# Output projection and context product in one block of a decoder layer, with score biases from keys of two batches

## What was changed

`project_out` and `project_context` become one block, `project_out_and_context`. In the last batch the context and chunk 0 of `wkv` are split between the tiles, into buffers that lie where the first batch's `attended` was; chunk 1 is split in halves after the last tile's product. The last two tiles are stored by the sync engine's queue. A score bias now takes keys of two batches as its weights, 128 columns of `kvT` as they lie, so that there are 16 such matmuls in place of 32, and those of one head follow the product of the next head. The copies by GpSimd are gone. The buffers of the later stages are laid out earlier, and the semaphores are cleared ahead of the block. In `cross_attend` one semaphore stands for two loads of `wf`.

```diff
+def project_out_and_context(nc, c, attended, w_raw, x, bo, x1, x1_bo, ctxT, wkv, bkvT, bqT, ct, w_first, w_ring, kvT, qbias, acc, x_first, wqT, wq_raw, wq_loaded):
...
+        kv_ps = ctx.enter_context(nc.psum_tensor("kv_ps", [P, 2, BANK], F32))
+        qb_ps = ctx.enter_context(nc.psum_tensor("qb_ps", [P, B // 2, XH], F32))
...
+        chunk = lambda rows: rows.rearrange("p g l -> p (g l)").rearrange("p (k n) -> p k n", k=KD)
+        CG = KD * CW // L
+        bo_b, ctx_raw = w_raw[:, 0, :], chunk(w_raw[:, 1:3])
+        bias, bq = w_raw[:, 7, 0:2 * XKV], w_raw[:, 7, 2 * XKV:2 * XKV + XH]
+        of_wo = lambda k: chunk(w_raw[:, k:k + 2])
+        of_batch = lambda b, half: chunk(attended[:, b * NKV + half * CG:b * NKV + (half + 1) * CG])
+        wkv_raw = [of_wo(3), of_wo(5), of_batch(0, 0), of_batch(0, 1), of_wo(1), of_wo(3), of_batch(LAST, 0), of_batch(LAST, 1)]
+        HALF = KD // 2
+        LOADS = {0: (0, 32), 1: (0, 32), 2: (1, 32), 3: (1, 32), 4: (2, 16), 5: (3, 16), 6: (4, 32), 7: (4, 32)}
+        wkv_part = lambda part, i: w_ring[part][:, (i - 1) % WS] if i else w_first[part][:]
+        half_of = lambda a, half: a[:, half * HALF:(half + 1) * HALF]
 
...
-            chunks = list(zip(wkv_raw, range(NCH)))
-            sp.dma_start(ctx_raw, ctxT.rearrange("(k p) n -> p k n", p=P)).then_inc(wkv_loaded, 16)
-            load_wkv(chunks[NCH - 2:])
+            sp.dma_start(bias, bkvT).then_inc(b_loaded, 16)
+            sp.dma_start(bq, bqT).then_inc(b_loaded, 16)
+            sp.dma_start(ctx_raw, ctxT.rearrange("(k p) n -> p k n", p=P)).then_inc(ctx_loaded, 16)
+            load_wkv(0)
+            load_wkv(1)
             for b in range(1, B):
                 load(b, 0)
                 load(b, 1)
-                sp.wait_ge(o_split[1], 2 * b)
-                load_wkv(chunks[2 * b - 2:2 * b])
+                if b == 1:
+                    sp.wait_ge(o_split[1], 2)
+                    load_wkv(2)
+                    load_wkv(3)
                 load(b, 2)
                 load(b, 3)
-            sp.wait_ge(wkv_loaded, 16 * (NCH + 1))
+            sp.wait_ge(ct_split, 1)
+            load_wkv(4)
+            sp.wait_ge(wkv_split, 1)
+            load_wkv(5)
+            sp.wait_ge(o_split[1], 2 * B)
+            load_wkv(6)
+            load_wkv(7)
+            for s in range(2):
+                sp.wait_ge(finished[s], 2 * B)
+                sp.dma_start(x1[(NT - 2 + s) * P:(NT - 1 + s) * P, :], z[:, s]).then_inc(stored[s], 16)
+                sp.wait_ge(biased[s], 2 * B)
+                sp.dma_start(x1_bo[(NT - 2 + s) * P:(NT - 1 + s) * P, :], x_in[:, s]).then_inc(bo_stored[s], 16)
+            sp.dma_start(wq_raw[:], wqT[0:2 * XD, :].rearrange("(h p) n -> p h n", p=P)).then_inc(wq_loaded, 16)
+            for s in range(2):
+                sp.wait_ge(stored[s], 16 * NT // 2 + 16)
+                sp.wait_ge(bo_stored[s], 16 * NT // 2 + 16)
+            sp.wait_ge(kv_summed, CH)
+            sp.wait_ge(wkv_split, 5)
+            for j in range(HT // 2):
+                sp.dma_start(acc[:, 2 * j:2 * j + 2], x1[2 * j * P:(2 * j + 2) * P, :].rearrange("(t p) n -> p t n", p=P)).then_inc(x_first[j], 16)
...
+            def project(h):
+                i = h // CH
+                pe.wait_ge(wkv_split, i + 1 + (i > 1))
+                if h >= 2:
+                    pe.wait_ge(kv_copied, h - 1)
+                for k in range(KD):
+                    if h == CH and k == HALF:
+                        pe.wait_ge(wkv_split, 3)
+                    for n, (hw, hc) in enumerate(SPLIT3):
+                        last = nc.tensor.matmul(kv_ps[:, h % 2, 0:NB], wkv_part(hw, i)[:, k, h % CH * XD:(h % CH + 1) * XD], ct[hc][:, k, :],
+                                                start=(k == 0 and n == 0), stop=(k == KD - 1 and n == 2))
+                last.then_inc(kv_summed, 1)
+
+            def score_bias(h):
+                pe.wait_ge(kv_copied, h + 1)
+                for pair in range(B // 2):
+                    last = nc.tensor.matmul(qb_ps[:, pair, h * XG:(h + 1) * XG], kvT[:, h, pair * P:(pair + 1) * P],
+                                            bq[:, h * XG:(h + 1) * XG], start=True, stop=True)
+                last.then_inc(qb_summed, 1)
+
+            pe.wait_ge(ct_split, 1)
+            pe.wait_ge(b_loaded, 32)
+            for h in range(2 * XKV):
+                project(h)
+                if 1 <= h <= XKV:
+                    score_bias(h - 1)
...
+            def wkv_high(i):
+                act.wait_ge(wkv_loaded[LOADS[i][0]], LOADS[i][1])
+                if i > WS:
+                    act.wait_ge(kv_summed, CH * (i - WS + 1))
+                nc.scalar.copy(wkv_part(0, i), wkv_raw[i]).then_inc(wkv_hi, 1)
+
+            def copy_kv(h):
+                act.wait_ge(kv_summed, h + 1)
+                nc.scalar.activation(kvT[:, h, :], kv_ps[:, h % 2, 0:NB], ACT.Identity, bias=bias[:, h:h + 1]).then_inc(kv_copied, 1)
+
             for k in range(KD):
                 nc.scalar.copy(w[0][:, k, :], w_raw[:, k, :]).then_inc(w_hi, 1)
-            with act.Fori(0, B) as b:
+            with act.Fori(0, LAST) as b:
                 for tt in range(TPB):
-                    s = tt % 2
-                    act.wait_ge(measured, 2 * TPB * b + 2 * tt + 2)
-                    nc.scalar.activation(std[:, s], agg[:, s, 1:2], ACT.Sqrt, bias=c.eps[:]).then_inc(rooted, 1)
-                    act.wait_ge(finished[s], 2 * b + tt // 2 + 1)
-                    act.dma_start(x1[bass.ds(b * L + tt * P, P), :], z[:, s]).then_inc(stored[s], 16)
-                    act.wait_ge(biased[s], 2 * b + tt // 2 + 1)
-                    act.dma_start(x1_bo[bass.ds(b * L + tt * P, P), :], x_in[:, s]).then_inc(bo_stored[s], 16)
+                    root(b, tt)
+                    store(b, tt)
+            root(LAST, 0)
+            store(LAST, 0)
+            act.wait_ge(o_split[1], 2 * LAST)
+            act.wait_ge(ctx_loaded, 16)
+            nc.scalar.copy(ct[0][:], ctx_raw).then_inc(ct_hi, 1)
+            root(LAST, 1)
+            store(LAST, 1)
+            wkv_high(0)
+            root(LAST, 2)
             for s in range(2):
-                act.wait_ge(stored[s], 16 * NT // 2 + 16)
-                act.wait_ge(bo_stored[s], 16 * NT // 2 + 16)
+                act.wait_ge(summed[s], 2 * B + CR)
+            for half in range(2):
+                nc.scalar.copy(half_of(wkv_part(0, 1), half), half_of(wkv_raw[1], half)).then_inc(wkv_hi, 1)
+            act.wait_ge(b_loaded, 32)
+            copy_kv(0)
+            wkv_high(2)
+            copy_kv(1)
+            root(LAST, 3)
+            for h in range(2, 2 * XKV):
+                copy_kv(h)
+                if h % CH == 0 and h // CH + 2 < NCH:
+                    wkv_high(h // CH + 2)
+                if h == XKV + 2:
+                    act.wait_ge(qb_summed, XKV)
+                    for hh in range(2):
+                        for b2 in range(2):
+                            nc.scalar.mul(qbias[hh * XL:(hh + 1) * XL, b2:B:2, :], qb_ps[b2 * XL:(b2 + 1) * XL, :, hh:XH:2], XA_SCALE).then_inc(qb_copied, 1)
...
+            def wkv_low(i):
+                dve.wait_ge(wkv_hi, i + 1 + (i > 1))
+                nc.vector.tensor_tensor(wkv_part(1, i), wkv_raw[i], wkv_part(0, i), ALU.subtract).then_inc(wkv_split, 1)
...
+            tile(LAST, 0)
+            dve.wait_ge(ct_hi, 1)
+            nc.vector.tensor_tensor(ct[1][:], ctx_raw, ct[0][:], ALU.subtract).then_inc(ct_split, 1)
+            tile(LAST, 1)
+            wkv_low(0)
+            tile(LAST, 2)
+            add_rows(LAST, 3)
+            for half in range(2):
+                dve.wait_ge(wkv_hi, 2 + half)
+                nc.vector.tensor_tensor(half_of(wkv_part(1, 1), half), half_of(wkv_raw[1], half), half_of(wkv_part(0, 1), half), ALU.subtract).then_inc(wkv_split, 1)
+            measure(LAST, 3)
+            wkv_low(2)
+            normalise(LAST, 3)
+            for i in range(3, NCH):
+                wkv_low(i)
...
-            for h in range(XKV + XKV // 2):
-                project(h)
-            pe.wait_ge(doubled, 2)
-            pe.wait_ge(b_loaded, 32)
-            for b in range(B):
-                for h in range(XKV):
-
-                    last = nc.tensor.matmul(qb_ps[:, b, h * XG:(h + 1) * XG],
-                                            k_twice[:, h * B + b].rearrange("p r m -> p (r m)"),
-                                            bq[:, h * XG:(h + 1) * XG], start=True, stop=True)
-            last.then_inc(qb_summed, 1)
-            for h in range(XKV + XKV // 2, 2 * XKV):
-                project(h)
...
-            pool.wait_ge(copied, XKV)
-            for r in range(2):
-                nc.gpsimd.tensor_copy(k_twice[:, :, r, :], kvT[:, 0:XKV, :].rearrange("p h (b m) -> p (h b) m", b=B)).then_inc(doubled, 1)
...
-        wf_loaded, wf_hi = [sem(f"wf_loaded{i}") for i in range(KD)], sem("wf_hi")
```

(189 more changed lines are left out.)

## The computation

```python
# x: (4, 512, 1024), ctx: (4, 64, 1024)
x = layernorm(x + attention(x) @ Wo_self)
q = (x @ Wq + bq).reshape(B, L, 8, 4, 128)
k, v = split(ctx @ Wkv + bkv, 2, axis=-1)       # 8 heads of 128 each
attn = softmax(einsum('blkgd,bmkd->bkglm', q, k) / sqrt(128))
x = layernorm(x + einsum('bkglm,bmkd->blkgd', attn, v) @ Wo + bo)
x = layernorm(x + feed_forward(x))
```

## The kernel as it stood

| what | value |
|---|---|
| median of 3 runs | 2330.93 us |
| the profiled execution's own time | 2330.84 us |
| its span | 2329.1 us |
| TensorE matmul (PE) busy | 2229.4 us, 96% |
| TensorE weight load (PEld) busy | 1900.8 us, 82% |
| VectorE (DVE) busy | 1668.5 us, 72% |
| ScalarE (ACT) busy | 1103.5 us, 47% |
| GpSimd (POOL) busy | 981.1 us, 42% |
| mean granted TensorE clock | 0.981 of full |

### Profiler output for the unedited kernel

The page is one execution under the profiler, slowest core; times in us unless marked ns, Lnnn a source line. Parts: engine busy times, 40 slices in busy tenths (PEclk is TensorE's granted clock), DMA queues, the critical chain, the costliest instruction groups (busy, mean ns, idle before and its releaser), DMA issues. The chain is left out here.

```text
span 2329.1 us, 39647 instructions
## 1 busy us (share of the span) xinstructions
PE 2229.4 (96%) x12498; PEld 1900.8 (82%) x12498; DVE 1668.5 (72%) x2977; ACT 1103.5 (47%) x2457; POOL 981.1 (42%) x1109
## 2 busy tenths in 40 slices
PE   8999799999999799789999999999999999979997
PEld 7888688888888688787888888877888888869997
DVE  5765499999999544437777777777777777756665
ACT  4212199999999100334343344444434433334342
POOL 4564188888888666112222222212222222232221
PEclk9999899999999899889999999999999999999998
DMA  5443345444444355332221212253222211131111
GB/s 189 153 131 101 106 131 147 113 109 108 109 110 99 133 212 207 147 109 73 72 72 54 72 54 72 90 177 131 71 72 72 72 59 67 56 117 72 63 64 54
DMA packets 134042, 240.07 MB, mean 103 GB/s; under 512 B 50177, under 2 KB 59393, under 8 KB 133985
## 3 DMA queue, kind: packets, MB, share of 16 engines
q1 hardware_dynamic: 127072, 214.17, 29.6%
q10 hardware_dynamic: 6912, 25.17, 2.7%
HBM read 165.87 MB, written 52.43 MB: 94 GB/s over the span
## 5 line engine op out<-in xcount | busy, mean ns | idle before, releaser
L1286 DVE TENSOR_TENSOR acc<-o_ps,acc 128x512 f32<-128x512 f32 x512 | 343.7, 688 | 106.6 <-PE o_ps L1125 99.0
L631 POOL TENSOR_TENSOR probs<-probs,share 128x128 f32<-128x128 f32 (+3 forms) x520 | 359.9, 723 | 78.5 <-DVE share L600 78.5
L1363 POOL TENSOR_TENSOR xp<-xp,xshare 128x512 f32<-128x512 f32 x64 | 66.8, 1044 | 637.0 <-DVE xshare L1275 637.0
L1196 ACT CAST uh<-gu_ps 64x512 fp32r<-64x512 f32 x256 | 148.6, 580 | 305.5 <-PE gu_ps L1085 302.3
L550 ACT ACTIVATE probs<-sc,low 128x128 f32<-128x128 f32 (+3 forms) x524 | 291.4, 602 | 0.0
L1261 DVE TENSOR_TENSOR ul<-gu_ps,uh 64x512 fp32r<-64x512 f32 x256 | 176.3, 689 | 86.2 <-ACT uh L1196 84.5
L604 DVE TENSOR_TENSOR pTl<-tp,pTh 128x512 fp32r<-128x512 f32 (+1 forms) x258 | 210.6, 816 | 6.5 <-ACT pTh L555 1.1
L1125 PE MATMUL o_ps<-uh,xpTh 128*128 128x512 f32 x512 | 207.6, 406 | 4.0 <-DVE acc L1286 3.6
L1095 PE MATMUL s_ps<-x1Th,gh 128*128 128x512 f32 x512 | 208.7, 408 | 1.5 <-DVE x1Tl L1292 0.9
L1356 POOL TENSOR_TENSOR xwol<-xwo_raw,xwoh 128x512 fp32r<-128x512 f32 x128 | 161.6, 1296 | 111.9 <-ACT xwoh L1190 111.9
L1095 PE MATMUL s_ps<-x1Tl,gh 128*128 128x512 f32 x512 | 203.1, 397 | 0.0
(11 more groups left out here) (210 smaller groups left out, 5530.2 us busy)
## 6 DMA issues: line engine op xcount, KB each, us to landing
wq_raw<-in_wqT_dram SPq DMA_DIRECT2D x32, 1024.0 KB, 4.9
xwo_raw<-in_xa_wo_dram SPq DMA_DIRECT2D x32, 1024.0 KB, 4.9
qT<-qs SPq DMA_DIRECT2D x396, 64.0 KB, 1.8
x_raw<-in_xT_dram SPq DMA_DIRECT2D x32, 256.0 KB, 3.1
qs<-qk_hi SPq DMA_DIRECT2D x32, 256.0 KB, 2.0
qs<-qk_lo SPq DMA_DIRECT2D x32, 256.0 KB, 2.0
rest<-both SPq DMA_DIRECT2D x64, 128.0 KB, 2.2
attended<-both SPq DMA_DIRECT2D x64, 128.0 KB, 2.3
```

The lines of the kernel that those rows point to most:

```text
L631: nc.gpsimd.tensor_tensor(s, s, share[:, j, q:q + 1].to_broadcast([P, PW[q]]), ALU.mult).then_inc(shared, 1)
L1286: nc.vector.tensor_tensor(a, o_ps[j][:], a, ALU.add).then_inc(added[j], 1)
```

## Measured

Faster: a run takes 1.0% less time than it did.

The changed kernel takes 2306.22 us, the median of 4 runs (2305.59 to 2307.16), against 2330.63 us of the kernel before (2330.21 to 2331.21, 4 runs). That is 24.4 us less, a ratio of 0.9895 with a 95% interval of 0.9878 to 0.9913. The profiled execution took 2307.16 us, its span is 2305.4 us, and the mean granted clock rose from 0.981 to 0.986.

What follows compares the result with a forecast made beforehand. TensorE was taken as the bound: its 75.5 us stretch falls to 50 (45.2 context matmuls, 4 biases, about 0.5 seams), 25 less; with 1 back for clearing, 2331 - 25 + 1 = 2307 us, range 2303 to 2314.

Steps and rivals of the forecast that it cites:

- The pause of 13.0 us: TensorE's gap between output projection and context product, 946.1 to 959.17 us: nearly all 13.0 us go with splits made early.
- The restart at half clock: TensorE starting again after the gap: 22 matmuls in 5 us where full rate is 102 in 12, about 2.9 us lost.
- The second spell: Half clock from 1000 to about 1013 us, beginning while score biases run; about 2.9 us less on context matmuls sharing it.
- Sizes of the biases: Score biases in the context product: 64 recorded matmuls, busy 11.0 us, become 32 at 4 us, about 7 less.
- The splits keep up with TensorE: Context product: a two-head chunk takes TensorE 5.6 us, its splits cost VectorE 2.29 and ScalarE 1.89.
- Clearing the semaphores costs about 1 us at the earlier seam: Clearing moves to the seam ahead of the projection, where TensorE stands too: about 1 us back.
- The way to a slower kernel: Four late chunks each expose a load of up to 8 us and both splits: some 28 us back, 2334 us; slower 0.03.
- the half clock come back in part: Interleaved biases in the context product still bring a half-clock spell like the old one: 6 us return, 2313 us.

## Afterwards

### Why the prediction was right

The change gained 24.4 us (2330.63 to 2306.22) because TensorE, which bounds the kernel here, lost a pause of 13.0 us and two spells at half clock, and half of its score-bias matmuls. From the last output-projection matmul to the end of the context product the way is 25.8 us shorter now (75.8 to 50.0), and nearly all of that came off the end. Of the 25.8 us, 9.9 came with the new score biases, 11.5 with joining the blocks and 4.4 with the early splits, each read from a kernel that has one part less. The forecast was 2307 us in a range of 2303 to 2314, and 2306.22 was measured. Its points one by one:

- **The pause of 13.0 us goes wholly.** Right: in the trace the first context matmul starts 0.45 us after the start of the last pair of projection matmuls, with no idle time. Most of the pause was the end of the block (normalising, biasing and storing the last tile, clearing the semaphores), and not the splits. With the splits put back after the last tile, but in one block, the pause was 2.77 us in the traced execution. That kernel took 2311.67 us; its stretch to the end of the context product was 4.4 us longer than with early splits, and 11.5 us shorter than in separate blocks with the same biases. The 11.5 hold the restart at half clock as well.
- **The restart at half clock cost 2.9 us.** Close: it was 2.6. With the new biases alone, the pause and the 0.50 clock after it stayed, and the context product with its biases took 52.1 us against 49.5 in the changed kernel. The row that the forecast names for its 2.9, 22 matmuls in 5 us, gives only 2.4 (5 less 22 times 12/102); the rest lies in the next 4 us, where the kernel before got 30 matmuls done instead of 34, at a granted clock of 0.84.
- **The second spell belongs to the score biases, not to the pause.** Right. With the biases alone moved and halved the spell was gone though the pause was there (2320.95 against 2329.65 us). With 32 of them put back in a row, and no pause, 10.2 us at half clock came back and the kernel took 2314.30 us. The Trainium skill, page "TensorE: Matmul & The Clock Gate", section "Part 1: The HAM clock gate (the "warmup" mystery)", has a gate that gives one of two clocks, 1.2 or 2.4 GHz, by how busy the engine has been. The trace agrees on the two levels, 0.50 and 1.00, but TensorE counted as fully busy by the profile all through the row. What it is in such a row that brings the lower clock, the few columns or something else, no run here separates.
- **Sizes of the biases.** The forecast had 4 us for the 32 recorded matmuls that remain and 10 us for the whole change of the biases. The remaining ones cost 3.5 us, and with them alone changed the context stretch shrank by 10.0 us and the kernel by 8.7.
- **The splits keep up with TensorE.** Right: no wait of TensorE is left in the context product of the changed kernel.
- **Clearing the semaphores costs about 1 us at the earlier seam.** Right in kind: TensorE's pause between attention and projection grew by 0.75 us, and it did so in each of the four kernels that clear there (13.14 to 13.17 us, against 12.40 and 12.41 in the two that don't).
- **The way to a slower kernel was that four late chunks of `wkv` expose their loads, of up to 8 us each, and both splits, 28 us in all.** It did not come about, but its load term was too small: the two chunks loaded during the last tile took 11.1 us to land (median), beside 7.3 for the two ahead of them. They were issued from 938.95 us and ScalarE split them at 975.89 and 982.10, each right behind a head's copy, so that even 11 us were covered. The 28 us do not follow from their terms either: load and splits of 12.2 us each would be 49 us for four chunks, or about 26 if each hid 5.6 us behind the product of the chunk before.
- **The forecast let the half clock come back in part as a possible case, at 2313 us.** It did not for biases between the heads; a row of only 16 brought 6.9 us of it and 3.0 us of time in the traced execution.

The spans differ by 23.7 us and the stretch by 25.8. Of the 2.1 us between them 0.75 is the longer pause between attention and projection. The rest is no effect of the change that these traces could show: all stages outside the stretch took 2253.3 us in the kernel before and 2255.4 in the changed one, but 2252.7 and 2255.6 in the two kernels with the biases in a row, which have the same code there. That the forecast came within 1 us is in this last part luck, since it had no term for such differences.

### What to carry to other kernels

When one stage ends in normalising, storing and a barrier, and the next begins with preparing its operands, put both into one block and prepare the first operands between the tiles: the tail then runs beside the next product, and what counts is the whole distance from the last matmul to the first, 13 us here, not the store alone. In this kernel a row of very narrow matmuls was dearer than its own time, since the clock fell during it and stayed low for the wide ones after it; laid between wide ones, the same matmuls left the clock full. And price a spell at half clock by matmuls per microsecond in the same trace, over the whole spell: here 22 in the 5 us after the pause, where the full rate is 102 in 12 us.

### What the runs showed of the hardware

With a row of 4-column matmuls of only 4.1 us (980.4 to 984.5) the granted clock fell to 1.2 GHz in the one traced execution, with TensorE busy 2.00 us of 2.00 in the stretch where it fell. An idle pause of 2.77 us left it at 1.00 in the one traced execution, while pauses of 13.0 and 13.1 us were followed by 0.50. The half clock lasted 13.7 us with 64 recorded narrow matmuls in the kernel before (granted clock 0.96 in 992 to 1000 us, 0.50 in the next 12 us, 0.91 in the 6 after them), 10.2 us with 64 in the joined block, and 6.9 us with 32. Clearing the semaphores between two blocks lengthened TensorE's pause there by 0.75 us in four kernels out of four. Loads of 1 MB took 7.3 us to land (median of two), and 11.1 us when issued right behind these and beside the stores of the last tiles.
